# The first layer's attention of all chunks as one program ahead of the loop, expert weights split on GpSimd in it

## The diff under test

`split_experts` and `attention` go. `attn0` becomes one program over all 16 pairs ("units") of the four chunks, ahead of the loop. It runs in slots -6 to 22. In slot g the key, latent, value or fold step of a chunk is made, and the query steps q0 and q1 (four heads each) of unit g + 4; in slot u the scores of unit u + 2, the maximum and exponential of u + 1, the normalising of u, the transposition of u - 1 and the mixing of u - 2; four slots after a chunk's last unit stands its head projection, and then its layer norm. The rotation of queries and keys moves from VectorE to GpSimd. GpSimd also splits the expert weights, in pieces of 512 columns, two a slot from slot -4 on, through three landing areas that lie in the buffer of the later `mamba` pack. All tokens are loaded at the start and stay in `tokens`. The gate inputs of the next chunk are loaded in `ffn`.

```diff
 
-SPLIT = 2048
-LANDINGS = 4
+PIECE = 512
...
@@ -575,16 +348,19 @@
         def _(sp):
             for name in FIRST:
                 sp.dma_start(k.packs[name][:, :], k.aps[name]).then_inc(k.loaded[name], 16)
-            sp.dma_start(k.Xin[:, :], k.aps["xT"][:, 0:CH]).then_inc(k.loaded["tokens"], 16)
-            for c in range(LANDINGS):
-                load_experts(k, sp, c)
-            for name in FIRST + ("tokens",):
+            for c in range(NCH):
+                sp.dma_start(k.tokens[:, c * CH:(c + 1) * CH],
+                             k.aps["xT"][:, c * CH:(c + 1) * CH]).then_inc(k.loaded[f"tokens{c}"], 16)
+            sp.dma_start(k.packs["ffn"][:, :], k.aps["ffn"]).then_inc(k.loaded["ffn"], 16)
+            load_slots(k, sp, slice(0, 256))
+            for name in FIRST:
                 sp.wait_ge(k.loaded[name], 16)
 
 
-def load_experts(k, sp, c):
-
-    sp.dma_start(k.landed[:, c % LANDINGS, :], k.aps["experts"][:, c * SPLIT:(c + 1) * SPLIT]).then_inc(k.loaded[f"experts{c}"], 16)
+def load_slots(k, sp, cols):
+
...
@@ -700,127 +446,360 @@
             link(nc.vector.scalar_tensor_tensor(rope[:, :], w["ropeW"], turn[:, 4:5], ropet[:, :], ALU.mult, ALU.add))
 
 
...
+    nc, w, tokens = k.nc, k.w, k.tokens
+    matmul, tt, copy = nc.tensor.matmul, nc.vector.tensor_tensor, lambda dst, src: nc.scalar.activation(dst, src, ACT.Copy)
+    NU, G, W = NPAIR, 8, CH
+    UNITS, SLOTS = NCH * NU, range(-6, NCH * NU + 7)
+    SCALE = float(96 ** -0.5)
+    PIECES = k.high.shape[1] // PIECE
+    cols = lambda c: slice(c * CH, (c + 1) * CH)
+    is_soft = lambda s: s is not None and s[1] not in ("lat", "fold", "val")
+
+    def steps_in(g):
+        x, i = divmod(g + 6, NU)
+        unit = [(g + 4, "q0"), (g + 4, "q1")] if 0 <= g + 4 < UNITS else [None, None]
+        return [(x, ("key", "lat", "fold", "val")[i]) if 0 <= x < NCH else None] + unit
+
+    order = [s for g in SLOTS for s in steps_in(g) if s]
+    softs, copies = [s for s in order if is_soft(s)], [s for s in order if not is_soft(s)]
+    step, soft_of, copy_of = ({s: n for n, s in enumerate(t)} for t in (order, softs, copies))
+
...
+        sb = lambda n, s, dt=F32: ctx.enter_context(nc.sbuf_tensor(f"a0_{n}", s, dt))
+        lat, kr, soft = sb("lat", [64, 2, CH]), sb("kr", [64, CH]), sb("soft", [64, 3, CH])
+        Q, K, V, O = sb("q", [96, 3, 8, PAIR]), sb("k", [96, 2, CH]), sb("v", [P, 3, NPAIR, 32]), sb("o", [P, 2, CH])
+        prob, probT = sb("prob", [P, 3, W]), sb("probt", [P, 2, W])
+        top, whole = sb("top", [P, 2, G]), sb("whole", [P, 2, G])
+        Z, cen, sq = k.Z, k.X, sb("sq", [P, CH])
...
+        table = w["rope"][:, :].unsqueeze(1).to_broadcast([64, BCH, SEQ])
+        bank = lambda s: k.ps[(1, 5, 6)[step[s] % 3]]
+        bankA, bankT = k.ps[7], k.ps[2]
+        scores = k.ps[0][:, 0:W]
+        landed = [k.sem(f"a0_landed{n}") for n in range(LANDINGS)]
+        landing = lambda n: k.packs["mamba"][:, n % LANDINGS * PIECE:(n % LANDINGS + 1) * PIECE]
+        block = ctx.enter_context(nc.Block())
+
+        @block.sync
+        def _(sp):
+            for n in range(PIECES):
+                if n >= LANDINGS:
+                    sp.wait_ge(low, n - LANDINGS + 1)
+                sp.dma_start(landing(n), k.aps["experts"][:, n * PIECE:(n + 1) * PIECE]).then_inc(landed[n % LANDINGS], 16)
+            sp.wait_ge(low, PIECES)
+            sp.dma_start(k.packs["mamba"][:, :], k.aps["mamba"]).then_inc(k.loaded["mamba"], 16)
+            sp.wait_ge(k.loaded["ffn"], 16)
+            sp.wait_ge(k.loaded["slots"], 32)
+
+        @block.tensor
+        def _(pe):
+            def score(u):
+                v, p = divmod(u, NU)
+                pe.wait_ge(logd, soft_of[u, "q1"] + 1)
+                pe.wait_ge(spun, soft_of[u, "q1"] + 1)
...
+                                     K[:, v % 2, tok], start=True, stop=True)
+                ins.then_inc(scored, 1)
+
+            def turn(u):
+                pe.wait_ge(weighed, u + 1)
+                if u:
+                    pe.wait_ge(turned_sb, u)
+                for c in range(4):
...
+            def put(s):
+                n, (x, kind) = step[s], s
+                if n >= 3:
+                    was = order[n - 3]
+                    if is_soft(was):
+                        pe.wait_ge(raised, soft_of[was] + 1)
+                    else:
+                        pe.wait_ge(copied, copy_of[was] + 1)
+                out = bank(s)
+                if kind == "key":
+                    pe.wait_ge(k.loaded[f"tokens{x}"], 16)
+                    ins = matmul(out[0:96, :], w["wkv"], tokens[:, cols(x)], start=True, stop=True)
+                elif kind == "lat":
+                    ins = matmul(out[0:64, :], w["wdq"], tokens[:, cols(x)], start=True, stop=True)
+                elif kind == "val":
+                        here = tokens[:, x * CH + p * PAIR:x * CH + (p + 1) * PAIR]
+                        ins = matmul(out[:, 32 * p:32 * p + 32], here, w["wkv"][:, 64:96], start=True, stop=True)
+                elif kind == "fold":
+                    pe.wait_ge(spun, soft_of[x, "key"] + 1)
+                    ins = matmul(out[0:64, :], w["fold64"], kr[:, :], start=True, stop=True)
+                else:
+                    v, p = divmod(x, NU)
+                    pe.wait_ge(copied, copy_of[v, "lat"] + 1)
+                    for h in range(4):
+                        ins = matmul(out[0:96, h * PAIR:(h + 1) * PAIR], w["wq0"][:, 4 * int(kind[1]) + h, :],
+                                     lat[:, v % 2, p * PAIR:(p + 1) * PAIR], start=True, stop=True)
+                ins.then_inc(raw, 1)
+
+            for u in SLOTS:
+                a, b, c = steps_in(u)
+                v, i = divmod(u - 6, NU)
+                if 0 <= u - 1 < UNITS:
+                    turn(u - 1)
+                if 0 <= v < NCH and i == 1:
+                    center(v)
+                if 0 <= v < NCH and i == 2:
+                    mean(v)
+                if a:
+                    put(a)
+                if 0 <= u + 2 < UNITS:
+                    score(u + 2)
+                if b:
+                    put(b)
+                if 0 <= u - 2 < UNITS:
+                    weigh(u - 2)
+                if c:
+                    put(c)
+                if 0 <= v < NCH and i == 0:
+                    mix_heads(v)
+
...
+            def get(s):
+                (x, kind), src = s, bank(s)
+                if not is_soft(s):
+                    act.wait_ge(raw, step[s] + 1)
+                if kind == "lat":
+                    copy(lat[:, x % 2, :], src[0:64, :]).then_inc(copied, 1)
+                elif kind == "val":
+                    if x >= 3:
+                        act.wait_ge(mixed, NU * (x - 2))
+                    copy(V[:, x % 3, :, :], src[:, 0:P].rearrange("p (n c) -> p n c", c=32)).then_inc(copied, 1)
+                elif kind == "fold":
+                    if x >= 2:
+                        act.wait_ge(scored, NU * (x - 1))
+                    copy(K[0:64, x % 2, :], src[0:64, :]).then_inc(copied, 1)
+                else:
+                    n = soft_of[s]
+                    if kind == "key":
+                        dst = K[64:96, x % 2, :]
+                        if x >= 2:
+                            act.wait_ge(scored, NU * (x - 1))
+                    else:
+                        dst = Q[64:96, x % 3, 4 * int(kind[1]):4 * int(kind[1]) + 4, :].rearrange("p h q -> p (h q)")
+                        if x >= 3:
+                            act.wait_ge(scored, x - 2)
+                    act.wait_ge(bounded, n + 1)
+                    nc.scalar.activation(soft[:, n % 3, :], soft[:, n % 3, :], ACT.Exp).then_inc(expd_soft, 1)
+                    copy(dst, src[64:96, :])
+                    act.wait_ge(expd_soft, n + 1)
+                    nc.scalar.activation(soft[:, n % 3, :], soft[:, n % 3, :], ACT.Ln, bias=1.0).then_inc(logd, 1)
+
+            for u in SLOTS:
+                a, b, c = steps_in(u)
+                v, i = divmod(u - 6, NU)
+                if 0 <= u - 3 < UNITS:
+                    copy_mixed(u - 3)
+                if 0 <= u - 1 < UNITS:
+                    copy_turned(u - 1)
+                if a:
+                    get(a)
+                if 0 <= u + 1 < UNITS:
+                    exp(u + 1)
+                if 0 <= v < NCH and i == 1:
+                    square(v)
+                if 0 <= v < NCH and i == 2:
+                    root(v)
+                if b:
+                    get(b)
+                if c:
+                    get(c)
+
+        @block.gpsimd
+        def _(pool):
+            piece = lambda t, n: t[:, n * PIECE:(n + 1) * PIECE]
+
+            def spin(s):
+                n, (x, kind) = soft_of[s], s
+                pool.wait_ge(raised, n + 1)
+                if kind == "key":
+                    dst = kr[:, :]
+                    if x:
+                        pool.wait_ge(raw, step[x - 1, "fold"] + 1)
```

(265 more changed lines are left out.)

263 lines of the change are left out of this document (6 added, 257 removed).

## What the kernel has to compute

```python
c_kv = x @ W_dkv
c_q = x @ W_dq
query_c = (c_q @ W_uq).reshape(B_, L_, N_HEAD, D_HEAD)
# _pope: softplus, then a rotation by cos and sin
query_r = _pope((c_q @ W_qr).reshape(B_, L_, N_HEAD, D_ROPE), angles_q[None, :, None, :])
key_r = _pope(kr_sel, angles_k[None, None, :, :])
scores = (einsum('bhld,bhlkd->bhlk', q_c, k_c) + einsum('bhld,blkd->bhlk', q_r, key_r)) * scale
attn = softmax(scores)
out = einsum('bhlk,bhlkd->bhld', attn, v) @ W_out
...
x = _layernorm(x + _L0_attn_ref(x, ...))
x = _layernorm(x + _L0_xattn_ref(x, ctx_512, itok, proj_in, proj_out))   # 8 experts
x = _layernorm(x + _L0_ffn_ref(x, router_w, router_b, w1, b1, w2, b2))   # 8 experts, top 2
```

## Baseline

| | |
|---|---|
| time, median of 3 runs | 2192.2 us (2190.62 to 2194.01) |
| profiled execution | 2192.7 us, span 2190.9 us |
| PE / PEld busy | 1801.7 us (82%) / 1173.0 us (54%) |
| DVE busy | 1305.4 us (60%) |
| ACT busy | 1015.0 us (46%) |
| POOL busy | 732.3 us (33%) |
| mean granted clock of TensorE | 0.853 |

### Profiler output for the unedited kernel

The page is one execution under the profiler, slowest core; times in us unless marked ns, Lnnn a source line. Parts: engine busy times, 40 slices in busy tenths (PEclk is TensorE's granted clock), DMA queues, the critical chain, the costliest instruction groups (busy, mean ns, idle before and its releaser), DMA issues. The chain is left out here.

```text
span 2190.9 us, 35893 instructions
## 1 busy us (share of the span) xinstructions
PE 1801.7 (82%) x14362; PEld 1173.0 (54%) x14362; DVE 1305.4 (60%) x1725; ACT 1015.0 (46%) x1759; POOL 732.3 (33%) x464
## 2 busy tenths in 40 slices
PE   2699689779879969889988899587888988768987
PEld 1467358457547727667766678134444444413555
DVE  4644544554364459899898996246655445434775
ACT  5445445545544545545555554224444444421433
POOL 0057046235405617567756768012210000000000
PEclk9699699779869959999999999659989788975997
DMA  5000000000000010000000000000000000000000
GB/s 218 6 1 1 6 5 1 6 6 0 6 6 1 1 58 1 1 1 1 1 1 1 1 1 1 30 1 2 1 2 1 1 1 1 2 0 1 4 10 11
DMA packets 4846, 21.93 MB, mean 10 GB/s; under 512 B 656, under 2 KB 1808, under 8 KB 3216
## 3 DMA queue, kind: packets, MB, share of 16 engines
q1 hardware_dynamic: 4688, 19.63, 2.5%
HBM read 18.58 MB, written 1.05 MB: 9 GB/s over the span
## 5 line engine op out<-in xcount | busy, mean ns | idle before, releaser
L1468 POOL TENSOR_TENSOR mb_hc<-mb_st,mb_cr 128x1024 f32<-128x1024 f32 x128 | 315.7, 2472 | 189.1 <-DVE mb_st L1558 165.3
L1558 DVE TENSOR_TENSOR_SCAN mb_st<-mb_da,psum 128x1024 f32<-128x1024 f32 x128 | 290.4, 2278 | 44.9 <-PE psum L1247 34.7
L1271 PEld LDWEIGHTS psum<-mb_hc,pack_const 128*128 128x128 f32 x2048 | 256.9, 199 | 31.0 <-issue 25.3
L1271 PE MATMUL psum<-mb_hc,pack_const 128*128 128x128 f32 x2048 | 263.5, 284 | 0.0
L1130 POOL TENSOR_TENSOR ffn_hl<-ffn_h,ffn_hh 128x512 fp32r<-128x512 f32 x128 | 164.8, 1289 | 140.3 <-ACT ffn_hh L1034 140.0
L913 POOL TENSOR_TENSOR moe_hl<-moe_h,moe_hh 128x512 fp32r<-128x512 f32 x64 | 82.6, 1316 | 338.6 <-ACT moe_hh L902 338.6
L1075 DVE SCALAR_TENSOR_TENSOR ffn_h<-psum,pack_ffn,ffn_s 128x512 f32<-128x512 f32 x128 | 95.7, 750 | 156.0 <-ACT ffn_s L1044 151.1
L1247 PE MATMUL psum<-mb_dg,mb_dut 64*128 64x256 f32 x1024 | 154.6, 422 | 28.7 <-DVE mb_st L1558 28.3
L1384 ACT ACTIVATE mb_da<-mb_dt,decay 128x512 f32<-128x512 f32 x256 | 169.4, 712 | 0.3 <-DVE mb_st L1558 0.2
L1330 ACT ACTIVATE mb_cr<-psum 128x512 f32<-128x512 f32 x128 | 76.0, 594 | 178.4 <-PE psum L1256 172.4
L1044 ACT ACTIVATE ffn_s<-psum,pack_ffn 128x512 f32<-128x512 f32 x128 | 87.9, 689 | 111.7 <-PE psum L638 111.6
(11 more groups left out here) (372 smaller groups left out, 3859.3 us busy)
## 6 DMA issues: line engine op xcount, KB each, us to landing
landed<-pack_experts_dram SPq DMA_DIRECT2D x8, 1024.0 KB, 8.1
pack_cross<-pack_cross_dram SPq DMA_DIRECT2D x1, 3086.0 KB, 10.0
pack_setup<-pack_setup_dram SPq DMA_DIRECT2D x1, 1313.0 KB, 6.8
Xin<-xT_dram SPq DMA_DIRECT2D x5, 256.0 KB, 2.7
pack_last<-pack_last_dram SPq DMA_DIRECT2D x1, 1088.5 KB, 5.2
out_dram<-tokens SPq DMA_DIRECT2D x4, 256.0 KB, 2.0
pack_mamba<-pack_mamba_dram SPq DMA_DIRECT2D x1, 894.0 KB, 8.9
pack_const<-pack_const_dram SPq DMA_DIRECT2D x1, 631.5 KB, 4.0
```

The costliest lines, as they stand in the source:

```text
L1271: ins = matmul(k.ps[6 + t][:, p * PAIR:(p + 1) * PAIR], w["ident"], parts[:, :, t, n, :], start=False, stop=i >= 2 * SLOTS - GN and n == G ...
L1468: nc.gpsimd.tensor_tensor(four(hC[:, u % STR, :]), four(st[:, u % STR, :]), by, ALU.mult).then_inc(read, 1)
L1558: nc.vector.tensor_tensor_scan(st[:, u % STR, :][:, way], a[:, way], x[:, way], 0.0, ALU.mult, ALU.add).then_inc(ran, 1)
```

## A guess before measuring

Before, latency bound the split and attention; in the new program's full slots GpSimd would bind, or TensorE at a low clock. 2192 - 232 removed + 158 added (125 + 8 + 25) = 2118 us, between 2090 and 2148.

## On the chip

The edit saved 3.4% of the run time.

The changed kernel takes 2120.8 us (2117.75 to 2122.62) against 2193.1 us: a ratio of 0.966, 95% interval 0.965 to 0.968. The two profiled spans are 2120.8 and 2190.9 us, 70.1 us apart.

A forecast was written before the change was run, and what follows sets the result against it.

The forecast's parts named there:

- a split stage of 22 us: Expert-weight split ahead of the attention: about 22 us of its 24.6 us window goes; a table load and the edges stay.
- 232 us removed: Removed in all: about 22 us of the split and about 4 x 53 us of attention.
- one pipelined program of 158 us: The added attention program: 125 us of full slots, 8 us of filling and 25 us of the last eleven slots.
- The main cause, overlap across the chunks: Attention, passed once in each of four chunks and bound by latency, becomes one pipelined program of 158 us.
- the filling: Start of the new attention program, before its full slots: 8 us added.
- That the split costs little beside the attention: Expert-weight split on GpSimd inside the attention slots: two rounding copies and two subtractions a slot, replacing about 22 us.
- The step that failed: Full slots -4 to 11: GpSimd has the most work, 7.1 to 8.1 us; taken as 7.8 us x 16 = 125 us.
- the other possible bound: Full slots: TensorE's share is 9.5 us at clock 0.66, 6.3 at full clock; a low clock would bind instead of GpSimd.
- The last eleven slots: End of the new attention program, with no queries and no splits: 25 us added.
- The rival: Attention slots become chains of waits of about 13 us; program 240 us, kernel about 2200 us; slower given 0.03.

## Review

### Why the prediction was right, and where its sum was off

The prediction was that four attention stages bound by latency and a split stage of 22 us (232 us removed) would become one pipelined program of 158 us, and the kernel 2118 us. It measured 2120.8 us, inside the range of 2090 to 2148 us. The main cause of the gain is that one program overlaps the chunks with one another: split into four programs, one for each chunk, the kernel took 2193.4 us, the time before the change.

**The main cause, overlap across the chunks, was right.** A chunk's attention before took 54.9 us with no engine busy for more than 38.2 us; one chunk did not fill the engines. With the new program made once for each chunk, the split still on GpSimd, each program took about 61 us. So the new order within a chunk and the free split gained nothing that the filling and draining of 17 slots for four units did not take back. One program over 16 units fills and drains once, and takes 174.1 us to the expert stage instead of 245.4. Those 71.3 us match the whole gain of 72.3 us.

**That the split costs little beside the attention was right.** With the split put back into a stage of its own ahead of the attention, the attention began 21.8 us later and the kernel took 2138.2 us, 17 us more than the changed kernel. From its first product to the expert stage the attention was then 5.7 us shorter, of which 3.3 us lie in a slot where TensorE ran at the high rate for longer.

**The step that failed: GpSimd does not set the full slots.** The prediction counted GpSimd's rotations and splits in a slot and took 7.8 us from that, 125 us for sixteen. It named a low clock of TensorE as the other possible bound, with 9.5 us of TensorE's work a slot at a clock of 0.66, but gave it no term in the sum. Measured, the sixteen took 132.5 us, with TensorE busy for 120.6 and GpSimd for 99.3. Where the granted clock was 0.50 (the low rate) a slot took 9.3 us, and TensorE waited 0.2 us in it; where it was 1.00 (the high rate) a slot took 7.1 us. GpSimd's load set neither. With all splits taken from GpSimd (49.6 us of its work in twelve slots) the slot at the low rate stayed at 9.29 us and the one at the high rate at 7.1 us. With the query products in one pass instead of two (19.9 us of TensorE's work in the same twelve) the slot at the low rate fell to 7.7 us, the one at the high rate stayed at 7.1 us, and the twelve together were 14.3 us shorter.

What sets the slots are two ways round through the in-order queues. At the low rate it goes through TensorE: scores, both query steps and the mixing, 6.5 us, and then four operations of VectorE, 9.3 us in all. A slot in which TensorE was busy for only 7.6 us took the same 9.3 us. At the high rate it goes through VectorE and ScalarE alone, 7.1 us from one unit's subtraction of the maxima to the next, and the scores of the unit behind start 0.15 us after it. Without the splits no engine was busy for more than 5.7 of the 7.1 us. So pricing a slot by its busiest engine was wrong at both rates. Whether GpSimd bound in the filling, where it was once busy for 8.6 of 8.8 us, was not tried.

Part of TensorE's load is of the change's own making. The queries are made for 128 tokens at a time instead of 512, so that each head's weights are loaded four times as often. In groups by line, the query products of one chunk before and then of all four chunks after:

```profile
L736 PE MATMUL psum<-a_lat,wq 64*96 64x512 f32 x16 | 11.1, 800 | 2.3 <-DVE a_q L772 1.9 <-DVE a_kr L772 0.4
```

```profile
L584 PE MATMUL psum<-a_lat,wq 64*96 64x128 f32 x256 | 55.1, 388 | 0.0
```

The other three chunks of the kernel before took longer than the first, and all four together 47.6 us. So it is 55.1 us against 47.6. This compares different mixes of the two rates, so how much of the 7.5 us is the cut was not separated.

**Other terms, and luck.** The last eleven slots took 31.2 us instead of 25, the filling 8.6 instead of 8; the program was 172.3 us, 14 more than predicted. Against that some 10 us more than predicted was removed. So the total came out within 3 us because two errors cancelled, and that is luck. Of the 10 us, 2 are a slip: the prediction's own terms, 22 and 4 x 53, add up to 234 us and not to 232. Another 2 us came from the load, which no longer waits for the `ffn` pack. Most of the rest came from the turns of the loop, 55.2 us shorter each instead of 53. VectorE's end of a chunk and what started the next turn, before:

```profile
221.84 0.76 DVE L303 TENSOR_TENSOR tokens<-psum,ffnn_rstd 128x256 f32 x2 [2.98 <-ACT ffnn_rstd L295]
...
227.46 1.97 PE L726 MATMUL psum<-Xin,pack_attn 128*64 128x512 f32 x2 [6.59 <-issue]
```

and after:

```profile
320.11 0.76 DVE L303 TENSOR_TENSOR tokens<-psum,ffnn_rstd 128x256 f32 x2 [2.98 <-ACT ffnn_rstd L295]
322.07 0.63 ACT L860 ACTIVATE moe_xh<-tokens 128x512 fp32r x1 [1.80 <-SPq L231]
```

The restart before the first product was 227.46 - 222.60 = 4.9 us; it is 322.07 - 320.87 = 1.2 us now, with ScalarE first. Some 1.5 us a turn went the other way: from the start of the expert stage to the end of the chunk it was 122.0 us before and 123.5 in the mean after. Why stays open.

**What kept it from ending slower.** The rival, that rings of three banks and in-order queues would stretch a slot to about 13 us, did not come: the sixteen slots took 8.3 us in the mean. Two came near it, with 11.8 and 12.4 us, but not for waits: they hold a chunk's head projection, and TensorE was busy for 11.5 and 12.1 us of them.

### What to carry to other kernels

When no engine is busy for more than some 70% of a stage (38.2 of 54.9 us here) that is repeated for independent pieces, pipeline across the pieces, not only within one: 16 units in one program took 174 us, and four programs of four units 245 us. Count a slot once with TensorE at its high and once at its low rate, and keep both as terms of the sum: here a slot took 7.1 or 9.3 us, and a pipeline with TensorE busy for 9.25 of 9.3 us still ran at the low rate. The busiest engine is only the least that a slot can take: follow one operation round the queues until it comes again, as with VectorE's subtraction here, 7.1 us later. Work can be put on an idle engine at little cost as long as something else sets the slot: 49.6 us of GpSimd's work made twelve slots at most 3.2 us longer. And where an instruction waits for several others, count which of them it needs: the 0.99 us wait that the profile puts down to GpSimd was one for VectorE, and it stayed when GpSimd's splits were gone.

### What the runs showed of the hardware

**The record of the granted clock and the rate of the products part ways.** The scores of one unit in the changed kernel, at 50.27, 76.70 and 101.85 us:

```profile
50.27 1.98 PE L514 MATMUL psum<-a_k,a_q 96*64 96x64 f32 x32 [1.22 <-POOL a_kr L708]
...
76.70 1.15 PE L514 MATMUL psum<-a_k,a_q 96*64 96x64 f32 x32 [0.66 <-POOL a_q L708]
```

The record of the granted clock, read in stretches of 5 us around them, says 1.00 at the first two and 0.50 at the third, but the first took 1.98 us, as the third did. The slot from the scores of unit 2 to those of unit 3 says the same: it took 8.81 us with TensorE busy for 8.22 us at a recorded 1.00, and 8.80 us with TensorE busy for the same 8.22 us at a recorded 0.50 in the kernel with the split ahead. From 21.8 to about 75 us the products ran at the low rate of 1.2 GHz, though TensorE was busy for 18.4 of the first 21.2 us of the program. That the low rate held so long beside so busy an engine was not expected, and what held it was not tried. The Trainium skill, "TensorE: Matmul & The Clock Gate", section "Seeing it yourself", says that the trace's clock events have been seen to be unreliable and are to be checked against another measure; this trace agrees, by the 1.98 us at a recorded 1.00. So a mean granted clock of this page or of a stretch is to be read with care, and the lengths of a repeated product are the safer reading.

**GpSimd and VectorE held each other up where both read SBUF.** Slot 5 of the changed kernel:

```profile
102.55 1.26 POOL L708 TENSOR_TENSOR a_q<-a_soft,rope 64x512 f32<-64x512 f32 x1 [0.84 <-DVE a_soft L740]
103.10 0.20 DVE L754 RECIPROCAL a_whole<-a_whole 128x8 f32<-128x8 f32 x1
103.34 1.03 DVE L755 TENSOR_TENSOR a_prob<-a_prob,a_whole 128x512 f32<-128x512 f32 x1
103.77 1.07 POOL L712 CAST high<-pack_mamba 128x512 fp32r<-128x512 f32 x1
```

VectorE's normalising, 0.69 us when alone, took 1.03 us and ended at 104.37 us, some 0.6 us after GpSimd's rotation ended at 103.81. The cast that followed on GpSimd took 1.07 us, and ended 0.47 us after VectorE was done; the second cast of the slot, with no normalising beside it, took 0.60 us. This fits the later one being held back for most of the overlap, but no run was made for it. The Trainium skill, "SBUF — State Buffer", section "Who interferes with whom", says that a VectorE instruction with two SBUF inputs contends with a GpSimd instruction that reads SBUF; the trace agrees, with 0.34 us on VectorE and 0.47 us on GpSimd. The sixteen normalisings had a mean of 0.98 us, 4.6 us over their undisturbed length in all. At the low rate that cost little, as TensorE had work meanwhile; at the high rate the normalising is part of the 7.1 us way round, and by that 0.34 us of it is this.
